# One group of edges in 20 picks its rows by one-hot products instead of gathers

### What is the reference?

```python
h = jnp.maximum(_layernorm(x, axis=-1), 0.0)            # x: 6250 x 128, float32
...
row, col = (edge_index[0], edge_index[1])               # src (random), dst (sorted), 200000 each
h = jnp.concatenate([x[row], edge_attr], axis=1)
h = h @ w1.T + b1
h = jax.nn.elu(batchnorm(h, bn1_w, bn1_b))
s = jax.ops.segment_sum(h, col, num_segments=n)
cnt = jax.ops.segment_sum(jnp.ones((h.shape[0],), h.dtype), col, num_segments=n)
agg = s / jnp.maximum(cnt, 1.0)[:, None]
out = jnp.concatenate([x, agg], axis=1) @ w2.T + b2
return jax.nn.elu(batchnorm(out, bn2_w, bn2_b))         # x + this is the output
```

### Which lines change?

One group in 20 (22, 42, ..., 382: 19 groups) is no longer gathered. The table P also stays on chip, in the place of x (`x_sb`), which is loaded again in the third stage. For a picked group, the 512 source numbers are broadcast to all partitions and put into a PSUM bank; VectorE compares them with the node numbers of each of the 49 tiles of P, and TensorE multiplies each tile by the result into one bank. These 49 steps are spread over the 19 groups before it. In the other groups the gathered rows are transposed into a bank of their own, and VectorE adds them to z in place of the identity products' accumulation. The edge loops of SyncE, TensorE, ScalarE and VectorE are written out instead of looped; banks are shared out anew (edge transposes 2 instead of 3, products 1 instead of 3, counts 1 instead of 2).

```diff
+    PICKED = range(GAP + 2, LOOPED, GAP)
+    REGULAR = GROUPS - len(PICKED)
+    assert FULL not in PICKED and PICKED[-1] < LOOPED
...
+    def blocks_of(step):
+        return [(j * NT + a, j, a) for j, g in enumerate(PICKED) for a in range(NT)
+                if g - (GAP - 1) + a * (GAP - 1) // NT == step]
...
+        node_hot = agg[:, 0, 0:RING * GE].rearrange("p (r e) -> p r e", e=GE)
+        src_all = agg[:, 0, RING * GE:(RING + 2) * GE].bitcast(I32).rearrange("p (r e) -> p r e", e=GE)
...
-        edge_bank = [ps[:, b, :] for b in range(NPS)]
-        z_bank = [ps[:, NPS + b, :] for b in range(NPS)]
+        edge_bank = [ps[:, b, :] for b in range(EDGE_BANKS)]
+        z_bank = ps[:, 2, :]
+        pick_bank = ps[:, 3, :]
+        g_bank = [ps[:, 4 + b, :] for b in range(2)]
+        cnt_bank = ps[:, 6, 0:WIN]
+        src_bank = ps[:, 7, :]
...
+            def load_sources(j):
+                n = PICKED[j]
+                wait(sp, src_ready, j - 1)
+                sp.dma_start(src_all[:, j % 2, :], src[n * GE:(n + 1) * GE].partition_broadcast(P)).then_inc(src_row_in[j % 2], 16)
+            for c in range(CHUNKS):
+                load_edges(c)
+                if c == 1:
+                    load_bases()
+                    sp.wait_ge(idx_kept, 3 * BLK)
+                    load_sources(0)
+                    load_sources(1)
...
+            def load_x_again(tile, tiles):
+                sp.dma_start(x_sb[:, ds(tile, tiles), :], x[ds(tile * P, tiles * P), :].rearrange("(t p) c -> p t c", p=P)).then_inc(x_again, 16)
...
+            pool.wait_ge(p_out, 16 * LTURNS)
+            for n in range(GROUPS):
+                if n in PICKED:
+                    continue
+                r = regular_to(n)
                 if n == H:
                     pool.wait_ge(idx_kept, BLK)
-                if n % H == 0:
-                    wait(pool, z_ready, n - U + H)
-                gather(n, P)
-            pool.wait_ge(z_ready, FULL - U + 1)
-            gather(FULL, TAIL_ROWS)
+                if r % H == 0:
+                    wait(pool, g_turned, min(r - U + H, REGULAR - U))
+                gather(n)
...
-            def turn_edges(it, s, rows):
-                n = count(it, s)
-                if s % H == 0:
-                    pe.wait_ge(e_in[s // H % 2], 16 * (uses(it, s, EB) + 1))
-                wait(pe, eT_ready, n - NPS + 1)
+            def turn_edges(n):
+                rows = rows_of(n)
+                if n % H == 0:
+                    pe.wait_ge(e_in[n // H % 2], 16 * (n // EB + 1))
+                wait(pe, eT_ready, n - EDGE_BANKS + 1)
                 for k in range(K):
-                    last = pe.transpose(edge_bank[s % NPS][:, k * rows:(k + 1) * rows],
-                                        e_buf[0:rows, s % EB, k * C:(k + 1) * C], ident[0:rows, 0:rows])
+                    last = pe.transpose(edge_bank[n % EDGE_BANKS][:, k * rows:(k + 1) * rows],
+                                        e_buf[0:rows, n % EB, k * C:(k + 1) * C], ident[0:rows, 0:rows])
                 last.then_inc(e_turned, 1)
 
-            def product(it, s, rows):
-                n = count(it, s)
-                bank = z_bank[s % NPS]
+            def product(n):
+                edges = K * rows_of(n)
                 pe.wait_ge(eT_ready, n + 1)
-                wait(pe, z_saved, n - NPS + 1)
-                pe.matmul(bank[:, 0:K * rows], wT[:, 1, :], t_buf[:, s % NPS, 0:K * rows], start=True, stop=False)
-                pe.wait_ge(g_in[s], 16 * K * (it + 1))
+                if n in PICKED:
+                    pe.matmul(pick_bank[:, 0:edges], wT[:, 1, :], t_buf[:, n % NPS, 0:edges], start=False, stop=True).then_inc(q_ready, 1)
+                else:
+                    wait(pe, q_saved, regular_to(n))
+                    pe.matmul(z_bank[:, 0:edges], wT[:, 1, :], t_buf[:, n % NPS, 0:edges], start=True, stop=True).then_inc(q_ready, 1)
+            def turn_gathered(n):
+                r = regular_to(n)
+                rows = rows_of(n)
+                pe.wait_ge(g_in[r % U], 16 * K * (r // U + 1))
+                wait(pe, z_saved, r - 1)
                 for k in range(K):
-                    last = pe.matmul(bank[:, k * rows:(k + 1) * rows], g_buf[0:rows, s, k * C:(k + 1) * C],
-                                     ident[0:rows, 0:rows], start=False, stop=(k == K - 1))
-                last.then_inc(z_ready, 1)
-            def window_counts(it, s, rows):
-                n = count(it, s)
+                    last = pe.transpose(g_bank[r % 2][:, k * rows:(k + 1) * rows],
+                                        g_buf[0:rows, r % U, k * C:(k + 1) * C], ident[0:rows, 0:rows])
+                last.then_inc(g_turned, 1)
+            def pick_rows(order, j, a):
+                if a == 0:
+                    wait(pe, picked_saved, j)
+                pe.wait_ge(node_hot_ready, order + 1)
+                pe.matmul(pick_bank, x_sb[:, a, :], node_hot[:, order % RING, :],
+                          start=(a == 0), stop=False).then_inc(node_hot_used, 1)
+            def window_counts(n):
+                rows = rows_of(n)
                 pe.wait_ge(cnt_hot, n + 1)
-                wait(pe, cnt_added, n)
+                wait(pe, cnt_added, n + 1)
                 for k in range(K):
-                    last = pe.matmul(win_bank[s % 2][:, 0:WIN], ones_bf[0:rows, :], hot_bf[0:rows, s % NPS, k, :],
+                    last = pe.matmul(cnt_bank, ones_bf[0:rows, :], hot_bf[0:rows, n % NPS, k, :],
                                      start=(k == 0), stop=(k == K - 1))
                 last.then_inc(cnt_ready, 1)
 
-            def turn_b(it, groups):
-                for s in range(groups):
-                    if isinstance(it, int) and it == TURNS and s == groups - 1:
-                        turn_edges(*TAIL, TAIL_ROWS)
-                    else:
-                        turn_edges(*norm(it, s + 1, U), P)
-                    window_counts(it, s, P)
-                    product(it, s, P)
-            turn_edges(0, 0, P)
-            edge_turns(pe, turn_b)
-            window_counts(*TAIL, TAIL_ROWS)
-            product(*TAIL, TAIL_ROWS)
-            pe.wait_ge(z_saved, GROUPS)
+            turn_edges(0)
+            for n in range(GROUPS):
+                if n + 1 < GROUPS:
+                    turn_edges(n + 1)
+                for block_now in blocks_of(n):
+                    pick_rows(*block_now)
+                window_counts(n)
+                product(n)
+                if n not in PICKED:
+                    turn_gathered(n)
+            pe.wait_ge(z_saved, REGULAR)
+            pe.wait_ge(picked_saved, len(PICKED))
...
-                act.activation(p_st[it % 2], p_bank[it % 2], ACT.Copy).then_inc(p_kept, 1)
+                act.activation(x_sb[:, it * LT:(it + 1) * LT, :].rearrange("p t c -> p (t c)"), p_bank[it % 2], ACT.Copy).then_inc(p_kept, 1)
...
+            def keep_z(n):
+                edges = K * rows_of(n)
+                act.wait_ge(q_ready, n + 1)
+                if n % H == 0:
+                    wait(act, z_out[n // H % 2], 16 * (n // EB))
                 wait(act, z_counted, n - EB + 1)
-                act.activation(z_buf[:, s % EB, 0:K * rows], z_bank[s % NPS][:, 0:K * rows], ACT.Identity,
-                               bias=vecs[:, 5:6]).then_inc(z_saved, 1)
-            def turn_b(it, groups):
-                for s in range(groups):
-                    keep_eT(it, s, P)
-                    before, slot = norm(it, s - 1, U)
-                    if exists(before):
-                        keep_z(before, slot, P)
+                bank, saved = (pick_bank, picked_saved) if n in PICKED else (z_bank, q_saved)
+                act.activation(z_buf[:, n % EB, 0:edges], bank[:, 0:edges], ACT.Identity, bias=vecs[:, 5:6]).then_inc(saved, 1)
+            def spread_sources(j):
+                act.wait_ge(src_row_in[j % 2], 16 * (j // 2 + 1))
+                wait(act, node_hot_ready, j * NT)
+                act.activation(src_bank.rearrange("p (k g) -> p k g", k=K),
+                               src_all[:, j % 2, :].rearrange("p (g k) -> p k g", k=K), ACT.Copy).then_inc(src_ready, 1)
 
             act.wait_ge(vec_in, 16 * 6)
-            edge_turns(act, turn_b)
-            keep_eT(*TAIL, TAIL_ROWS)
-            keep_z(TURNS, SHORT - 1, P)
-            keep_z(*TAIL, TAIL_ROWS)
+            keep_eT(0)
+            for n in range(GROUPS):
+                if n + 1 < GROUPS:
+                    keep_eT(n + 1)
+                keep_z(n)
+                for j, g in enumerate(PICKED):
+                    if n == g - GAP - 1:
+                        spread_sources(j)
...
+            def statistics(n):
+                if n in PICKED:
+                    dve.wait_ge(picked_saved, picked_to(n) + 1)
+                else:
+                    dve.wait_ge(z_saved, regular_to(n) + 1)
+                if n >= LOOPED:
```

(170 more changed lines are left out.)

31 lines of the change are left out of this document (16 added, 15 removed).

### What does the profiler show before the change?

One profiled execution on the slowest core, in us unless ns is written; L12 is line 12 of the kernel. 1 busy time (PEld: TensorE's weight loads), 2 busy tenths in 40 slices (PEclk: granted clock), 3 DMA queues, 4 the chain that ended last, 5 costly groups with the idle time before them and its releaser, 6 DMA issues.

```text
span 2520.7 us, 42448 instructions
## 1 busy us (share of the span) xinstructions
PE 1802.0 (71%) x12227; PEld 1335.8 (53%) x12227; DVE 927.0 (37%) x2172; ACT 787.5 (31%) x1261; POOL 1752.1 (70%) x1819
## 2 busy tenths in 40 slices
PE   5766666666666666666666666666666599999996
PEld 4544445444444444544445444444444478888883
DVE  6322222222222222222222222222222478888886
ACT  5322222222222222222222222222222255555554
POOL 5777777777777777777777777777777645555543
PEclk8888887888888887788887888888888799999997
DMA  6545444544445444454454444545445477677751
GB/s 175 178 157 160 155 162 153 158 160 155 162 153 164 154 155 161 153 158 159 154 162 152 155 162 153 164 153 159 158 153 165 141 254 238 233 242 237 243 183 51
DMA packets 163489, 424.88 MB, mean 169 GB/s; under 512 B 33640, under 2 KB 53502, under 8 KB 163451
## 3 DMA queue, kind: packets, MB, share of 16 engines
q1 hardware_dynamic: 113116, 321.73, 35.9%
q0 software_dynamic: 50048, 102.50, 16.2%
q10 hardware_dynamic: 288, 0.26, 0.0%
HBM read 315.50 MB, written 108.86 MB: 168 GB/s over the span
## 4 chain that ended last, share of the span: by engine, by line
POOL 60%; issue 19%; PE 17%; DMA 2%; DVE 1%; ACT 1%; DVEq 0%; POOLq 0%; SPq 0%; ACTq 0%
POOL edge_buf L511 58%; PE ps L701 7%; PE ps L712 7%; PE ps L722 2%; POOL edge_buf L544 1%; DMA edge_buf<-p_table,src_idx 1%; PE ps L776 0%; PE ps L777 0%; PE ps L662 0%; DVE edge_buf L929 0%; DMA x_sb<-in_x 0%; DMA p_table<-edge_buf 0%; ACT edge_buf L914 0%; ACT edge_buf L916 0%; DMA edge_buf<-z_edges 0%
## 5 line engine op out<-in xcount | busy, mean ns | idle before, releaser
L511 POOL DMA_INDIRECT edge_buf<-p_table,src_idx x1564 | 1479.5, 946 | 487.4 <-issue 475.1
L662 PEld LDWEIGHTS ps<-ident,edge_buf 128*128 128x128 f32 x3128 | 498.9, 238 | 994.1 <-DMA edge_buf<-p_table,src_idx 958.0
L662 PE MATMUL ps<-ident,edge_buf 128*128 128x128 f32 x3128 | 556.5, 334 | 643.3 <-DMA edge_buf<-p_table,src_idx 643.3
L988 DVE BATCH_NORM_STATS2 stats<-edge_buf 128x512 f32 (+1 forms) x384 | 266.6, 694 | 1390.7 <-ACT edge_buf L843 1388.3
L843 ACT ACTIVATE edge_buf<-ps,vecs 128x512 f32<-128x512 f32 x391 | 268.5, 687 | 1466.5 <-PE ps L662 1466.5
L659 PE MATMUL ps<-edge_buf,wT 128*128 128x512 f32 (+1 forms) x782 | 543.2, 783 | 0.0
L544 POOL TENSOR_SCALAR edge_buf<-edge_buf,bn_k 128x1024 f32<-128x1024 f32 x196 | 233.8, 1193 | 213.4 <-PE ps L701 197.5
L650 PE MATMUL ps<-ident,edge_buf 128*128 128x128 f32 x1564 | 299.3, 326 | 0.6 <-DVE flag L972 0.6
L866 ACT ACTIVATE edge_buf<-ps,minus_one 128x1024 f32<-128x1024 f32 x196 | 218.0, 1112 | 198.6 <-PE ps L701 198.6
L1063 DVE SCALAR_TENSOR_TENSOR edge_buf<-edge_buf,ps 128x1024 f32<-128x1024 f32 x196 | 237.7, 1213 | 18.9 <-ACT edge_buf L866 10.4
L650 PEld LDWEIGHTS ps<-ident,edge_buf 128*128 128x128 f32 x1564 | 236.6, 172 | 0.8 <-issue 0.8
(11 more groups left out here) (93 smaller groups left out, 548.2 us busy)
## 6 DMA issues: line engine op xcount, KB each, us to landing
edge_buf<-in_edge_attr SPq DMA_DIRECT2D x130, 768.0 KB
z_edges<-edge_buf SPq DMA_DIRECT2D x130, 768.0 KB, 3.5
edge_buf<-z_edges SPq DMA_DIRECT2D x130, 768.0 KB, 4.2
edge_buf<-p_table,src_idx POOLq DMA_INDIRECT x1564, 2.5
p_table<-edge_buf SPq DMA_DIRECT2D x7, 448.0 KB, 3.0
agg<-inverse_counts SPq DMA_DIRECT2D x31, 101.0 KB, 4.5
out<-edge_buf SPq DMA_DIRECT2D x12, 256.0 KB, 2.3
x_sb<-in_x SPq DMA_DIRECT2D x1, 896.0 KB, 6.9
```

What stands on the lines that cost most here:

```text
L511: pool.indirect_dma_start(out=g_buf[0:rows, n % U, k * C:(k + 1) * C], out_offset=None, in_=p_dram[:, :], in_offset=bass.IndirectOffsetOnA ...
L662: last = pe.matmul(bank[:, k * rows:(k + 1) * rows], g_buf[0:rows, s, k * C:(k + 1) * C], ident[0:rows, 0:rows], start=False, stop=(k == K ...
L988: dve.bn_stats(own, z_buf[:, s % EB, 0:K * rows]).then_inc(z_counted, 1)
```

### How long did it take before?

| what | value |
|---|---|
| time | 2526.07 us; the profiled execution 2522.5 us, its span 2520.7 us |
| busy over the span | PE 1802.0, PEld 1335.8, DVE 927.0, ACT 787.5, POOL 1752.1 us |
| first gather, last gather | start at 40.0 and 1995.0 us |
| 1000 to 2000 us | PE busy 657.35, DVE 241.82, ACT 240.90, POOL 753.28 us; granted clock 0.82; DMA engines 0.49 busy |
| 2040 to 2300 us (third stage) | PE busy 257.60, DVE 221.72, ACT 150.00, POOL 137.33 us; granted clock 1.00; DMA engines 0.72 busy |
| L662, identity products of gathered rows | 1.16 us for one group (eight matmuls) at the full clock; idle before them 643.3 us, ended by the gathers' DMA |

### Faster or slower?

The edit saved 4.2% of the run time.

The changed kernel takes 2419.69 us (median of 4 runs, 2417.15 to 2422.05) against 2526.36 us before (2525.74 to 2528.33): ratio 0.9576, 95% interval 0.956 to 0.9593, so 103 to 111 us less. The profiled execution was 2419.61 us, its span 2417.8 us.

A forecast was written before the change was run, and what follows sets the result against it. GpSimd's gathers were taken to set the pace between about 60 and 2000 us: 2526 us, less 95 for gathers not issued, plus 4 at the stage's end, gives 2435. Predicted 2436 us, 8 in 10 between 2425 and 2472.

The forecast's parts named there:

- 19 x 4 x 1.25 = 95 us: Stage of gathers, GpSimd: 19 groups of four gathers at 1.25 us each come off the chain, 95 us.
- 93 of the 95.4 us of 20 groups: Stage of gathers, TensorE: 49 us regular groups, 2 us picked group, 42 us one-hot products must fit into 95.4 us.
- the 2.6 us for a regular group: TensorE, stage of gathers: turned rows 0.60, edge transposes 0.60, counts 0.26, product called 0.85; taken as 19 x 2.6 = 49 us.
- the 1.10 us for the product: TensorE, stage of gathers: the product's two matmuls at full clock, called 0.85 us with the drain off for a stream.
- The 42 us: TensorE, stage of gathers: one-hot products of a picked group, 49 tiles x 0.85 us.
- 70 of 95 us: VectorE, stage of gathers: 1.25 us per group now, added sum about 0.68, each of 49 comparisons some 0.65 us.
- The clock rose, as was assumed: TensorE, stage of gathers: granted clock would rise from eight tenths toward full, reached at nine tenths busy or more.
- The strongest rival: Stage of gathers: TensorE stays near clock 0.82 and becomes the bound, about 2770 us; all slower outcomes together 0.12.
- The term of +4 us at the end of the stage: End of the stage of gathers: additions behind the 10.6 us aggregation and four clears finish last groups 3 to 5 us later.
- the sum 2526 - 95 + 4 = 2435: Whole kernel: time before, less 95 us of gathers, plus 4 us at the stage's end, gives 2435 us.
- The range: Whole kernel time: 8 in 10 between 2425 and 2472 us, around a prediction of 2436 us.
- the written-out loops would cost issue time: Unrolled loops: may cost a little issue time; no size was given.

### Why was the prediction right in its direction and missed the size?

**The main cause: GpSimd issues 76 gathers fewer.** It was forecast as 19 x 4 x 1.25 = 95 us. With all other parts of the change kept and no group picked, the kernel took 2528.0 us, the same as the one before (2528.96 us on that chip); with the same 19 groups neither gathered nor picked it took 2434.07 us. That is 93.9 us for the gathers alone, of the 106.7 us measured; in the traces the run of gathers is 95.6 us shorter between these two kernels, and 92.2 us (1955.0 to 1862.8) between the kernel before and the changed one. This part was right.

**The picking is hidden, with more room than forecast.** It was forecast that TensorE would need 93 of the 95.4 us of 20 groups, "very tight". It is busy 89% of the time at a clock of 0.97. The term was mis-sized: the 2.6 us for a regular group was to be the sum of single durations of 0.60, 0.60, 0.26 and 0.85 us. These make 2.3; 2.6 comes out only with the 1.10 us for the product that the forecast had put aside. And they overlap: from start to start the turned rows take 0.43 us, the edge transposes 0.44, the counts 0.10, and with one group in 12 picked, where TensorE was the bound (853.36 of 860 us busy), a regular group came to 2.0 us at most beside 42 us for the picked one. The 42 us were right. VectorE was forecast at 70 of 95 us and is busy 69% of the time, 66 us; a comparison takes 0.69 us in a row of three (0.743 us alone) instead of 0.65. That the picking is off the path, to within a few us, is shown by two runs on one chip: with the 19 groups neither gathered nor picked, and VectorE's program moved by 60 empty instructions, 2420.25 us; the changed kernel, moved by 64, 2425.55 us. The third stage's turns (13.45 and 13.65 us) account for about 6 us, which is all of the difference of 5.3 us.

**The clock rose, as was assumed, and brings nothing by itself.** The granted clock (1.00 would be all at the 2.4 GHz level) from 140 to 1000 us was 0.82 before, 0.74 with no group picked, 0.77 and 0.74 in two kernels with the 19 groups left out, 0.97 with one group in 20 picked and 1.00 with one in 12. TensorE's busy time there was 572, 520, 521 and 539, 762 and 853 of 860 us: the clock is higher where much work was added, though not in strict order between 520 and 539 us. A clock that is low where little is asked of TensorE and rises with its work is what the Trainium skill's page "TensorE: Matmul & The Clock Gate", section "What's actually happening", describes as throttled by default and released by activity; the traces agree. That the clock brings nothing by itself follows from the same two runs on one chip: 2420.25 us at 0.74 and 2425.55 us at 0.97. The strongest rival, TensorE held near 0.82 and 2770 us, was no danger because the clock rose. But TensorE as the bound is real: with one group in 12 the kernel took 2662.2 us.

**The term of +4 us at the end of the stage was wrong.** It was said that the additions, standing behind VectorE's aggregation of 10.6 us and four clears, would finish the last groups 3 to 5 us later. The aggregation does hold TensorE up for 8 us, at 1881 to 1889 us, but the last gather is issued only at 1902.7 us, and by then TensorE has caught up: at 1902.34 us it has waited for the gathers again.

```profile
1877.35 10.55 DVE L1104 BATCH_NORM_AGGREGATE late_stats<-stats 128x2 f32<-128x2304 f32 x1
...
1889.46 0.32 PE L757 MATMUL ps<-hot_bf,ones_bf 128*128 128x48 bf16 x4 [8.09 <-DVE agg L1126]
...
1902.34 0.88 PE L740 MATMUL ps<-ident,edge_buf 128*128 128x128 f32 x4 [1.36 <-DMA edge_buf<-p_table,src_idx]
```

The third stage began 7.4 us after the last gather's start. In the kernel before it was 12.2 us in the profiled execution and 8.0 us in the same program with 54 empty instructions, so the 4.8 us between the two first traces can't be put down to the change. The term is rather none at all: 4 us of the 15 that the forecast was off.

**The step that failed is that the sum 2526 - 95 + 4 = 2435 left the third stage out.** VectorE's code there is the same, and I took the stage as unchanged, at 0 us. It became 6.2 us shorter (443.7 to 437.5 us), 0.2 us in each turn, because the written-out loops moved VectorE's loop of that stage to another place in its program. Before, an instruction 66 above a multiple of 256 lies inside the loop: it comes 0.11 us late in each turn, and the jump back takes 0.274 us instead of 0.191 us, 6 us over 31 turns. With 64 empty instructions in front of it the changed kernel turns in 13.65 us again and takes 0.9608 of the time before instead of 0.9576; with 60 in the kernel that neither gathers nor picks the 19 groups, turns fall from 13.65 to 13.45 us and the ratio from 0.9625 to 0.9585. How the pause reaches the other engines is argued and not shown. TensorE is nearly the bound of that stage, busy 376.31 us of 380 before and 378.66 of 380 after, so part of the pause shows as its idle time; VectorE's own wait there is ended by its issue alone, and its sequencer also loads each group's base from memory in 0.30 us.

**What adds up.** 94 us for the gathers and 6 for the loop's place make 100 of the 106.7 us. The place may be worth 8 us rather than 6: from GpSimd's first instruction of the third stage to the end, the six traces whose loop lies across such a place took 513.6 to 516.9 us, and the two others 507.7 and 506.6 us, and putting the place back cost the changed kernel 8 us. The rest of the 106.7 us, between 1 and 11 us by the interval and by these two values, isn't assigned by a run. Part of it may be the 12.2 us between the stages in the kernel before, which in the other traces were 7.0 to 9.8 us where GpSimd was the bound; how often the kernel before has the long one stays open. So of the 15 us that the forecast was off, 4 are the term at the stage's end, 6 to 8 are the third stage, and the rest is open. The range ended at 2425 us because it had no room for a gain outside of the gathers. That the written-out loops would cost issue time didn't show: with them and no group picked the time was 0.9996 of the time before.

### What carries over to other kernels?

When the engine that gathers is the bound, handing a fixed share of its work to an idle engine is worth that share (93.9 us here, where 95 were handed over), even if the other way is eight times dearer for a group (42 us of products for 5.0 us of gathers), as long as the other engine has room; price the other engine from start to start and not by single durations, and find its limit with one run beyond it. When a change moves code, look at loops behind it that it doesn't touch: compare the time of a turn in both traces before anything there is explained by the change. Here a loop of 115 instructions gained 1.5% a turn from 60 empty instructions ahead of it, and lost it again with 64 in another kernel; what counts is where the loop comes to lie.

### What did the runs show of the hardware that was not expected?

- In VectorE's program every instruction that came late by about 0.11 us in each turn of the third stage was number 578, 4161, 5185 or 5697, all 65 or 66 above a multiple of 256, in six traces. (The count may be off by one or two; why the place is not the multiple itself isn't shown.) In the second stage's loop of the kernel before, and of the same with 54 empty instructions, the 321st comes 0.10 us late (0.134 us behind the one ahead of it against 0.035 in the loop's other groups, and 0.243 against 0.147), which is 65 above 256; so the distance is 256 and not 512. In the third stage, loops that hold such a number also jump back in 0.27 us, the two that hold none in 0.19 us.
- The Trainium skill's page "Runtime: NRT & Kernel Launch", section "Instruction fetch mechanics", says that instructions are fetched in blocks of 256 and calls the cost of crossing a block mostly hidden. The traces agree with the distance. The cost they show is about 0.2 us in each turn of a loop that lies across such a place.
- The picking's new work on VectorE leaves GpSimd's gathers alone: their mean is 948 ns after and 946 ns before, though after the change one in two overlaps a comparison of source numbers (L1092). The few long ones (1.0 us and more: 33 of 1564 before, 44 of 1488 after) overlap the 0.35 us comparison of target nodes (L1000, L1110) in all cases but one each, while it overlaps only about one gather in four in all. Whether the one holds up the other was not tried.
